# Flamingo gated block on one core: maxima of two jobs together in every other step

## Chip, cores and metric

The kernel runs on one core of a Trainium2 chip. The metric is the device time of one execution in microseconds (us), lower is better.

## What is computed

x has shape (4, 512, 512), the context (4, 1601, 512). Masking is causal at the end of the 1601 keys; the feed-forward part quantizes rows and weights to fp8 steps, with 512 inner and 1408 hidden columns. In short:

```python
def block(x, ctx):
    x = x + tanh(g_xattn) * mha(layernorm(x), ctx, ctx)      # 16 heads of 32
    return x + tanh(g_ffn) * ffn(layernorm(x))

def mha(q, k, v):
    scores = einsum('bhqd,bhkd->bhqk', qh, kh) / sqrt(32)
    scores = where(causal, scores, -10000.0)
    return einsum('bhqk,bhkd->bhqd', softmax(scores), vh)

def ffn(x):                                # scale_x: per row max / 448
    qx, sx, sc = reorder_quantize(x, up_index)
    t = silu(qlinear(qx, w_gate)) * qlinear(qx, w_up)
    return qlinear(reorder_quantize(t), w_down)
```

## The kernel before, in words

**Groups and steps.** Attention goes in 16 groups gg (4 batches times 4 groups of 4 heads), each in 26 steps u: two pairs of heads, and 13 tiles of 128 keys for each (`STEPS`, L47). Step numbers run on as at = 26 gg + u. In a step TensorE computes, for two heads, the scores of one key tile against the 512 queries (`scores`, L867: four matmuls over 97 rows, with mask matmuls L889 in the last tiles), ScalarE takes the exponentials (`exps`, L648), and TensorE multiplies those of two steps ago with the values (`values`, L892; fp32). Each head's scores have one PSUM bank (0 and 1), so a step's scores wait for the exponentials of the step before; banks 2 and 3 gather the output.

**Maxima.** Softmax needs each row's maximum ahead of the exponentials. It is computed a group ahead: 26 jobs for the next group (`chunks`, L53), each up to 512 keys by 128 queries for two heads. `max_turn` (L816) does two matmuls over 32 rows each (L826) into two PSUM banks, and where the causal edge falls into the chunk four mask matmuls (L831); `max_reduce` (L1131, reduction L1137) takes the maxima on VectorE. Jobs 4 to 7 and 12 of each half of 13 have a mask; 4 to 7 are narrower. `max_job_at` gives one job to every step, `AHEAD` = 6 steps early. `max_finish` (L1139) makes the row shifts in step 20; `shift_turn` (L835) transposes them in step 23, and ScalarE copies them (L628).

**Bank pairs.** Everything else that passes through PSUM takes one of two bank pairs, 4-5 and 6-7, in turn, in the order in which jobs are numbered (`numbered`, L125). `free_slot` (L783) makes TensorE wait until the job before in that pair has been read. Jobs are: maxima, staged transposes, the turn of the output, the suffix, the shift, the weights, and the feed-forward products.

**Staging.** Keys and queries for the group after next are transposed by `stage_turn` (L798; keys L813, queries L805) in steps 10, 13 and 19; ScalarE makes the high half (`stage_high`, L605), VectorE the low half (`stage_low`, L1124, L1128), and SP's queue then copies them into place (`put_heads`, L353). SP's key loads wait for the transposes.

**Output.** `out_copy` (L642) copies a pair's output in steps 2 and 15, `out_turn` (L858) transposes it in steps 4 and 17, `join_out` (L1158) joins and divides it on VectorE, `add_update` (L473) adds it on POOL. `suffix_turn` (L843) and `suffix_weigh` (L1150) do the sums of masked values in step 8.

**Weights.** In the steps from 1 to 96 the weights are quantized in 26 jobs: 4 every 7 steps, then 22 every 3 steps. VectorE takes statistics (L1054) in a job's first step and the exponent, rounder and sum (L1033, L1037, L1044) in its third, POOL subtracts (`weight_quant`, L432) in the fourth, and TensorE turns them (`weight_turn`, L954) in the fifth.

**Feed-forward.** A tile of 128 rows runs over 27 steps, from step 15 of each group from group 4 on: statistics and rounding of the rows (16, 18), `rows_turn` (L910) in 20, the gate and up products (`up_turn`, L918, L928) in steps 22, 24, 0 and 2, VectorE's scaling (`gate_scaled`, L1213) in the same steps, `gate_up` on POOL (L450, L454) a step later, `hidden_chunk` on VectorE (L1221, L1227) in 25, 1, 3 and 5, hidden statistics in 5, ScalarE's scaling (L703, L704) in 6 and 7, VectorE's rounding (L1040, L1044) in 7 and 8, `hidden_turn` (L933) in 12, and `down_turn` (L943, L951) in 14. The last four tiles and part of the one before come after the groups.

**Order.** Nothing is planned at run time: each engine's list is written out by the loops over `at` below, with semaphore waits. Within a step TensorE does staging, output turn, suffix, maxima, shift, scores, values, feed-forward, weights; VectorE finish, staging, join, suffix, maxima, statistics, feed-forward, weights.

```python
                if turned_at(at) is not None:
                    out_turn(pe, turned_at(at))
                if gg < GALL and u == SUF_AT:
                    suffix_turn(pe, gg)
                if max_job_at(at) is not None:
                    max_turn(pe, *max_job_at(at))
```

Of the kernel before, what the change touches and what calls it, by code (L numbers as in the profile page):

```python
# [5 lines left out]
def flamingo_gated_block(nc, x_d, ctx_d, gx_d, gf_d, wg_d, wu_d, wd_d, didx_d, out_d):  # L6
# [16 lines left out]
    GALL = B * NG  # L23
    NEAR = SK - S
    NT = (SK + P - 1) // P
# [20 lines left out]
    PAIRS = GH // 2  # L46
    STEPS = PAIRS * NT  # L47
# [16 lines left out]

    AHEAD = 6

    def max_job_at(at):

        gg, j = divmod(at + AHEAD, STEPS)
        return (gg + 1, j) if gg + 1 < GALL else None  # L70

    STAGE_AT, SUMS_AT, SUF_AT, FINISH_AT, MT_AT = {10: 1, 13: 2, 19: 0}, 6, 8, STEPS - AHEAD, 23
    NORM_AT, X_STATS_AT, OUT_STATS_AT = (8, 9, 14, 16), (12, 13, 14, 15), (6, 7, 8, 9)
    PARTS = (1, 2, 0)
    LAST = GALL * STEPS
# [37 lines left out]
    def weight_turn_at(j):  # L113
        return weight_base(j) + (6 if j < DC else 4)

    def turned_at(at):

        pp, rest = divmod(at - 4, NT)
        return pp - 1 if rest == 0 and 1 <= pp <= GALL * PAIRS else None

    banks, before_in_bank, latest, dve_count, act_count = {}, {}, {}, {}, {}

# [20 lines left out]
        numbered("max", 1, j)  # L145
    for at in range(END):
        gg, u = divmod(at, STEPS)
        if gg + 2 < GALL and u in STAGE_AT:
            numbered("stage", gg + 2, STAGE_AT[u])
        if turned_at(at) is not None:  # L150
            numbered("turn", turned_at(at))
        if gg < GALL and u == SUF_AT:
            numbered("suf", gg)
        if max_job_at(at) is not None:
            numbered("max", *max_job_at(at))
        if gg + 1 < GALL and u == MT_AT:
            numbered("shift", gg + 1)
        for n, k in tiles_at(at):
            if k == ROWS_AT:
                numbered("rows", n)  # L160
            if k in UP_AT:
                numbered("up", n, UP_AT.index(k))
            if k == HIDDEN_AT:
                numbered("hidden", n)
            if k == DOWN_AT:
                numbered("down", n)
        for j in range(NJ):
            if at == weight_turn_at(j):
                numbered("weight", j)
# [12 lines left out]
    with ExitStack() as ctx:  # L182
# [459 lines left out]
        def out_copy(act, pp):  # L642
            act.wait_ge(pv_done, 2 * (pp + 1) * NT)
            if pp >= 1:
                act.wait_ge(o_tr, pp)
            nc.scalar.copy(oT[0:64 + VW, :], ps[0:64 + VW, 2 + pp % 2, :]).then_inc(o_ev, 1)
# [71 lines left out]
        def _(act):  # L718
# [13 lines left out]
            for at in range(END):  # L732
                gg, u = divmod(at, STEPS)
                if gg + 2 < GALL and u in STAGE_AT:
                    stage_high(act, gg + 2, STAGE_AT[u])
                if gg < GALL:
                    exps(act, gg, u)
                if turned_at(at + 2) is not None:
                    out_copy(act, turned_at(at + 2))
                if gg + 1 < GALL and u == MT_AT:  # L740
                    shift_copy(act, gg + 1)
                    masked_weight(act, gg + 1)
                    put_shift(act, gg + 1)
                if gg + 2 < GALL and u in NORM_AT:
                    norm_cols(act, gg + 2, [NORM_AT.index(u)])
                for n, k in tiles_at(at):
                    if k == 0:
                        norm_rows(act, n)
                    if k == 2:
                        scale_rows(act, n)  # L750
                    if k == ROWS_AT:
                        turn_rows(act, n)
                    if k in UP_AT:
                        take_up(act, n, UP_AT.index(k))
                    if k - 1 in UP_AT:
                        bend_gate(act, n, UP_AT.index(k - 1))
                    if k in (17, 18):
                        scale_hidden(act, n, k - 17)
                    if k == HIDDEN_AT:
                        turn_hidden(act, n)  # L760
                for j in range(NJ):
                    if at == weight_turn_at(j):
                        weight_keep(act, j)
                    if at == weight_base(j) + 1:
                        weight_scale(act, j)
# [200 lines left out]
        def _(pe):  # L966
# [12 lines left out]
            pe.wait_ge(gate_th, 1)  # L979
            for at in range(END):  # L980
                gg, u = divmod(at, STEPS)
                if gg + 2 < GALL and u in STAGE_AT:
                    stage_turn(pe, gg + 2, STAGE_AT[u])
                if turned_at(at) is not None:
                    out_turn(pe, turned_at(at))
                if gg < GALL and u == SUF_AT:
                    suffix_turn(pe, gg)
                if max_job_at(at) is not None:
                    max_turn(pe, *max_job_at(at))
                if gg + 1 < GALL and u == MT_AT:  # L990
                    shift_turn(pe, gg + 1)
                if gg < GALL:
# [266 lines left out]
        def _(dve):  # L1259
# [18 lines left out]
            for at in range(END):  # L1278
                gg, u = divmod(at, STEPS)
                if gg + 1 < GALL and u == FINISH_AT:  # L1280
                    max_finish(dve, s, gg + 1)
                if gg + 2 < GALL and u in STAGE_AT:
                    stage_low(dve, gg + 2, STAGE_AT[u])
                if turned_at(at) is not None:
                    join_out(dve, s, turned_at(at))
                if gg < GALL and u == SUF_AT:
                    suffix_weigh(dve, gg)
                if max_job_at(at) is not None:
                    max_reduce(dve, *max_job_at(at))
                if NG <= gg < GALL and gg % NG == 0:  # L1290
                    if u in OUT_STATS_AT:
                        out_stats(dve, s, gg // NG - 1, OUT_STATS_AT.index(u))
# [83 lines left out]
```

## Time and profile before

| what | value |
|---|---|
| median of 3 runs | 1105.18 us (1104.02 to 1105.2) |
| the profiled execution | 1104.15 us, its span 1102.4 us |
| mean granted TensorE clock | 0.963 |
| TensorE / VectorE / ScalarE / POOL busy | 87% / 76% / 62% / 29% |

The span runs from the first to the last instruction; all times in the rows count from its start. PE is TensorE's matmuls, PEld its weight loads, DVE is VectorE, ACT ScalarE. In a timeline row stand the start, the duration, the engine, the line, the operation with its operands, and how many are merged; in brackets, the idle time before it and what ended it. Group 2 lies at 187 to 248 us, group 6 at 427 to 485.5, group 7 at 485.5 to 544. Matmul ends are modelled, so matmuls are best compared by their starts.

### The profile page before, as it was taken

How to read it: one execution, taken by the hardware profiler on the slowest of the kernel's cores; microseconds unless marked ns; L12 is line 12 of the kernel's file. 1: busy time of each engine (PE TensorE's matmuls, PEld its weight loads, DVE VectorE, ACT ScalarE, POOL GpSimd, SP SyncE). 2: the span in 40 equal slices, each digit the busy share in tenths (PEclk: the TensorE clock that was granted, in tenths of full speed). 3: DMA queues.
4: the chain of work that ended last, by engine and by line, in shares of the span. 5: the costliest groups of instructions: out<-in, count | busy, mean ns of one | idle time of the engine just before them, and what ended most of it. 6: DMA issues, size and time to landing. Idle time of an engine off the chain costs nothing.

```text
span 1102.4 us, 21027 instructions
## 1 busy us (share of the span) xinstructions
PE 954.4 (87%) x7706; PEld 395.7 (36%) x7706; DVE 842.9 (76%) x1414; ACT 687.7 (62%) x1391; POOL 314.3 (29%) x336
## 2 busy tenths in 40 slices
PE   4588789988899999999989999999989999985574
PEld 2223333333333433343433333343434343432441
DVE  7777788888778787777787878687877777545875
ACT  2156566777657666767666767676666766774532
POOL 3011334434101323132232324141323132434222
PEclk9998898999899999999999999999999999998777
DMA  7962422232484312122941221216912020000000
GB/s 151 131 201 60 109 83 59 70 97 69 104 115 75 84 40 60 41 60 78 135 77 45 64 70 31 70 31 136 123 41 61 10 61 11 1 11 11 1 21 19
DMA packets 157230, 74.87 MB, mean 68 GB/s; under 512 B 111096, under 2 KB 142920, under 8 KB 157128
## 3 DMA queue, kind: packets, MB, share of 16 engines
q1 hardware_dynamic: 155240, 67.70, 28.7%
q0 software_dynamic: 1760, 5.77, 1.8%
q8 instruction: 61, 1.00, 0.4%
q14 instruction: 41, 0.34, 0.1%
q10 hardware_dynamic: 128, 0.07, 0.0%
HBM read 43.28 MB, written 4.19 MB: 43 GB/s over the span
## 4 chain that ended last, share of the span: by engine, by line
PE 43%; DVE 38%; issue 11%; ACT 5%; POOL 3%; DVEq 0%; POOLq 0%; ACTq 0%
DVE mch L1137 18%; PE ps L907 13%; PE ps L883 8%; PE ps L928 6%; PE ps L826 5%; PE ps L951 4%; DVE ff L1044 2%; PE ps L831 2%; ACT pr L656 2%; DVE ff L1040 1%; DVE ff L1213 1%; DVE upd L1180 1%; DVE cmb L1170 1%; PE ps L889 1%; POOL t_T L437 1%
## 5 line engine op out<-in xcount | busy, mean ns | idle before, releaser
L656 ACT ACTIVATE pr<-ps 128x512 f32<-128x512 f32 (+4 forms) x832 | 396.6, 530 | 195.5 <-PE ps L883 106.2
L1137 DVE TENSOR_REDUCE mch<-ps 128x2 f32<-128x1024 f32 (+4 forms) x416 | 432.3, 1055 | 58.7 <-PE ps L826 26.8
L907 PE MATMUL ps<-pr,vf 128*33 128x512 f32 (+4 forms) x1664 | 379.7, 536 | 0.3 <-ACT pr L656 0.3
L883 PE MATMUL ps<-qst,kst 97*64 97x512 f16 (+4 forms) x1600 | 250.0, 370 | 10.6 <-ACT pr L656 8.3
L826 PE MATMUL ps<-kTh,qTh 32*128 32x512 f16 (+4 forms) x832 | 155.1, 371 | 56.4 <-DVE mch L1137 39.1
L826 PEld LDWEIGHTS ps<-kTh,qTh 32*128 32x128 f16 x832 | 39.4, 91 | 269.0 <-DVE mch L1137 111.0
L883 PEld LDWEIGHTS ps<-qst,kst 97*64 97x64 f16 (+1 forms) x1600 | 77.3, 111 | 99.4 <-ACT pr L656 62.9
L907 PEld LDWEIGHTS ps<-pr,vf 128*33 128x33 f32 (+1 forms) x1664 | 86.5, 112 | 57.1 <-issue 4.4
L1213 DVE SCALAR_TENSOR_TENSOR ff<-ps,scs,wsb 128x352 f32<-128x352 f32 x56 | 32.5, 583 | 54.8 <-PE ps L928 54.8
L466 POOL TENSOR_TENSOR t_q<-ff 128x768 bf16<-128x768 f32 (+1 forms) x24 | 40.2, 1677 | 88.0 <-DVE ff L1044 88.0
L928 PE MATMUL ps<-wgu,t_T 128*64 128x352 bf16 x768 | 65.3, 312 | 0.0
L1128 DVE TENSOR_TENSOR kTl<-ps,kTh 128x1024 f16<-128x1024 f32 (+1 forms) x32 | 31.6, 991 | 41.2 <-ACT kTh L612 41.0
L889 PE MATMUL ps<-maskT,idb 128*64 128x128 bf16 (+2 forms) x576 | 61.5, 213 | 0.0
L450 POOL TENSOR_TENSOR ff<-ff,wsb 128x352 f32<-128x352 f32 x48 | 46.2, 962 | 52.6 <-DVE ff L1213 50.0
L1044 DVE TENSOR_TENSOR ff<-ff 128x512 f32<-128x512 f32 (+3 forms) x66 | 56.7, 860 | 5.2 <-ACT ff L704 0.5
L471 POOL TENSOR_TENSOR xs<-xs,ff 128x512 f32<-128x512 f32 x14 | 18.1, 1293 | 135.8 <-DVE ff L1255 135.8
L928 PEld LDWEIGHTS ps<-wgu,t_T 128*64 128x64 bf16 x768 | 43.7, 110 | 33.4 <-issue 21.3
L684 ACT ACTIVATE ff<-ps,scs 128x352 f32<-128x352 f32 x48 | 26.6, 553 | 43.0 <-PE ps L928 43.0
L454 POOL TENSOR_TENSOR ff<-ff 128x352 f32<-128x352 f32 x48 | 51.7, 1076 | 3.8
L478 POOL TENSOR_TENSOR xs<-xs,upd 128x256 f32<-128x256 f32 x32 | 23.6, 737 | 101.3 <-DVE upd L1180 101.3
L505 POOL TENSOR_TENSOR cw<-w,count 128x16 f32<-128x16 f32 x16 | 3.9, 246 | 165.0 <-ACT w L639 165.0
L831 PE MATMUL ps<-idb,maskT 128*64 128x128 bf16 (+2 forms) x640 | 47.1, 230 | 0.0
(155 smaller groups left out, 1192.6 us busy)
## 6 DMA issues: line engine op xcount, KB each, us to landing
kst<-kTh SPq DMA_DIRECT2D x128, 100.1 KB, 2.2
ksrc<-in_ctx SPq DMA_DIRECT2D x16, 768.0 KB
vf<-in_ctx SPq DMA_DIRECT2D x48, 256.0 KB, 5.4
kst<-kTl SPq DMA_DIRECT2D x64, 100.1 KB, 2.4
xs<-in_x SPq DMA_DIRECT2D x16, 256.0 KB, 4.1
qst<-qTh SPq DMA_DIRECT2D x128, 32.0 KB, 2.5
near<-in_ctx SPq DMA_DIRECT2D x4, 1024.0 KB, 6.9
out<-xs SPq DMA_DIRECT2D x16, 256.0 KB, 2.0
```

Source lines behind the costliest of these rows:

```text
L450: nc.gpsimd.tensor_tensor(t_u[e][:, cols], t_u[e][:, cols], wsb[:, I + c * CW:I + (c + 1) * CW], ALU.mult).then_inc(gated, 1)
L454: nc.gpsimd.tensor_tensor(t_u[e][:, cols], t_u[e][:, cols], t_g[e][:, cols], ALU.mult).then_inc(gu_ready, 1)
L656: nc.scalar.activation(pr[0:kn, n % NP, q0:S], ps[0:kn, j, q0:S], ACT.Exp, scale=SCALE).then_inc(ex_done, 1)
L826: last = nc.tensor.matmul(slot(job)[:, 512 * i:512 * i + k1 - k0], qTh[rows, gg % 2, qt * P:(qt + 1) * P], kTh[rows, gg % 2, k0:k1], start ...
L831: last = nc.tensor.matmul(slot(job)[a:e, 512 * i + lo - k0:512 * i + hi - k0], maskT[:, a:e], idb[:, lo - d0:hi - d0], start=False, stop=True)
L883: last = nc.tensor.matmul(ps[a:e, j, q0:S], kst[s][0:ST, r, k0 + a:k0 + e], qst[s][0:ST, r, q0:S], start=True, stop=(t < DT))
L889: last = nc.tensor.matmul(ps[a:e, j, q0:q0 + n_m], idb[:, a:e], maskT[:, m0:m0 + n_m], start=False, stop=True)
L907: nc.tensor.matmul(ps[64 * j:64 * j + VW, 2 + pp % 2, q0:S], vf[0:kn, t, h, :], pr[0:kn, n % NP, q0:S], start=(t == 0), stop=(t == NT - 1) ...
L928: last = nc.tensor.matmul(ps[a:e, bank(job) + side, 0:CW], qxT[:, k, a:e], wgu[:, k, side * I + c * CW:side * I + (c + 1) * CW], start=(k ...
L951: last = nc.tensor.matmul(ps[a:e, bank(job), :], qtT[:, c, a:e], wdn[:, c, :], start=(c == 0), stop=(c == IT - 1))
L1044: return nc.vector.tensor_tensor(v, v, m, ALU.add)
L1137: nc.vector.tensor_reduce(mch[:, qt, 2 * hp:2 * hp + 2, c], both[:, :, 0:k1 - k0], AX.X, ALU.max).then_inc(dve_free, 1)
```

## The change

In every even step TensorE and VectorE now do two jobs of maxima (those of this step and the next), ahead of everything else of the step but VectorE's finish; odd steps have none. The staged transpose of step 10 moves to 11, the suffix from 8 to 9, and the output's turn, join and addition from 4 to 5 (in the groups; after the last one it stays at 4). The numbering of the bank pairs follows. The copies of the output stay in steps 2 and 15.

```diff
-    def max_job_at(at):
-
-        gg, j = divmod(at + AHEAD, STEPS)
-        return (gg + 1, j) if gg + 1 < GALL else None
-
-    STAGE_AT, SUMS_AT, SUF_AT, FINISH_AT, MT_AT = {10: 1, 13: 2, 19: 0}, 6, 8, STEPS - AHEAD, 23
+    def max_jobs_at(at):
+
+        both = [divmod(one + AHEAD, STEPS) for one in (at, at + 1)] if at % 2 == 0 else []
+        return [(gg + 1, j) for gg, j in both if gg + 1 < GALL]
+
+    STAGE_AT, SUMS_AT, SUF_AT, FINISH_AT, MT_AT = {11: 1, 13: 2, 19: 0}, 6, 9, STEPS - AHEAD, 23
+    TURN_AT, COPY_AT = {5: 1, 17: 0}, {2: 1, 15: 0}
...
+    def pair_at(at, steps):
+
+        gg, u = divmod(at, STEPS)
+        return PAIRS * gg - steps[u] if u in steps and PAIRS * gg - steps[u] >= 0 and (gg < GALL or steps[u]) else None
+
     def turned_at(at):
-
-        pp, rest = divmod(at - 4, NT)
-        return pp - 1 if rest == 0 and 1 <= pp <= GALL * PAIRS else None
+        return pair_at(at, TURN_AT if at < LAST else {4: 1})
...
     for at in range(END):
         gg, u = divmod(at, STEPS)
+        for job in max_jobs_at(at):
+            numbered("max", *job)
...
-        if max_job_at(at) is not None:
-            numbered("max", *max_job_at(at))
...
-                if turned_at(at + 2) is not None:
-                    out_copy(act, turned_at(at + 2))
+                if pair_at(at, COPY_AT) is not None:
+                    out_copy(act, pair_at(at, COPY_AT))
...
                 gg, u = divmod(at, STEPS)
+                for job in max_jobs_at(at):
+                    max_turn(pe, *job)
                 if gg + 2 < GALL and u in STAGE_AT:
                     stage_turn(pe, gg + 2, STAGE_AT[u])
...
-                if max_job_at(at) is not None:
-                    max_turn(pe, *max_job_at(at))
...
                     max_finish(dve, s, gg + 1)
+                for job in max_jobs_at(at):
+                    max_reduce(dve, *job)
                 if gg + 2 < GALL and u in STAGE_AT:
                     stage_low(dve, gg + 2, STAGE_AT[u])
...
-                if max_job_at(at) is not None:
-                    max_reduce(dve, *max_job_at(at))
```

## Rows read from the trace of the kernel before

**Rows 1.** The page: busy time by engine, and the chain that ended last.

```profile
PE 954.4 (87%) x7706; PEld 395.7 (36%) x7706; DVE 842.9 (76%) x1414; ACT 687.7 (62%) x1391; POOL 314.3 (29%) x336
...
PE 43%; DVE 38%; issue 11%; ACT 5%; POOL 3%; DVEq 0%; POOLq 0%; ACTq 0%
...
DVE mch L1137 18%; PE ps L907 13%; PE ps L883 8%; PE ps L928 6%; PE ps L826 5%; PE ps L951 4%; DVE ff L1044 2%; PE ps L831 2%; ACT pr L656 2%; DVE ff L1040 1%; DVE ff L1213 1%; DVE upd L1180 1%; DVE cmb L1170 1%; PE ps L889 1%; POOL t_T L437 1%
```

**Rows 2.** Windows, groups 2 and 6: us, busy PE, PEld, DVE, ACT, POOL; clock.

```profile
187.00:248.00 61.00, 53.47 (x423) 21.45 (x423) 53.35 (x98) 43.89 (x99) 22.42 (x23) 1.00 0.30 82
...
427.00:485.50 58.50, 55.70 (x474) 22.61 (x472) 45.38 (x73) 40.23 (x82) 16.80 (x19) 1.00 0.19 48
```

**Rows 3.** Timeline, TensorE and ScalarE, a plain step of group 7: start, duration, line.

```profile
496.01 0.39 PE L826 MATMUL ps<-kTh,qTh 32*128 32x512 f16 x2
...
497.75 0.39 PE L826 MATMUL ps<-kTh,qTh 32*128 32x512 f16 x2
...
496.78 1.09 ACT L656 ACTIVATE pr<-ps 128x512 f32<-128x512 f32 x2 [0.65 <-PE ps L883]
```

**Rows 4.** Timeline, a step of group 15, without maxima.

```profile
978.73 0.60 PE L883 MATMUL ps<-qst,kst 97*64 97x512 f16 x4
...
980.02 0.68 PE L883 MATMUL ps<-qst,kst 97*64 97x512 f16 x4
```

**Rows 5.** Timeline, maxima in the prologue, TensorE at 1.2 GHz.

```profile
25.10 1.03 PE L826 MATMUL ps<-kTh,qTh 32*128 32x512 f16 x4 [0.51 <-DVE mch L1137]
...
28.16 0.61 PE L826 MATMUL ps<-kTh,qTh 32*128 32x512 f16 x2 [0.52 <-DVE mch L1137]
```

**Rows 6.** Timeline, group 7: up products, and what VectorE and POOL do around them.

```profile
482.82 1.36 PE L928 MATMUL ps<-wgu,t_T 128*64 128x352 bf16 x16
...
486.59 1.36 PE L928 MATMUL ps<-wgu,t_T 128*64 128x352 bf16 x16
...
490.77 1.36 PE L928 MATMUL ps<-wgu,t_T 128*64 128x352 bf16 x16
...
487.99 0.58 DVE L1213 SCALAR_TENSOR_TENSOR ff<-ps,scs,wsb 128x352 f32<-128x352 f32 x1 [0.53 <-PE ps L928]
...
488.69 1.24 DVE L1221 SCALAR_TENSOR_TENSOR ff<-ff 128x352 f32<-128x352 f32 x1
...
490.40 1.22 DVE L1137 TENSOR_REDUCE mch<-ps 128x2 f32<-128x1024 f32 x1
...
493.80 0.52 DVE L1221 SCALAR_TENSOR_TENSOR ff<-ff 128x352 f32<-128x352 f32 x1
...
488.62 0.93 POOL L450 TENSOR_TENSOR ff<-ff,wsb 128x352 f32<-128x352 f32 x1 [1.66 <-DVE ff L1213]
...
493.81 1.29 POOL L454 TENSOR_TENSOR ff<-ff 128x352 f32<-128x352 f32 x1
```

**Rows 7.** Timeline of TensorE, group 7, steps 21 and 23.

```profile
532.60 0.39 PE L826 MATMUL ps<-kTh,qTh 32*128 32x512 f16 x2 [0.94 <-DVE mch L1137]
...
538.16 0.38 PE L840 MATMUL ps<-idh,m 128*4 128x128 f16 x4 [0.37 <-DVE ff L1213]
```

**Rows 8.** Timeline of TensorE, group 7: steps 10 to 15.

```profile
506.56 1.09 PE L813 MATMUL ps<-idf,ksrc 128*128 128x128 f32 x8
...
510.02 0.36 PE L826 MATMUL ps<-kTh,qTh 32*128 32x449 f16 x2
...
511.60 0.26 PE L826 MATMUL ps<-kTh,qTh 32*128 32x193 f16 x2
...
514.93 0.31 PE L826 MATMUL ps<-kTh,qTh 32*128 32x321 f16 x2 [0.70 <-ACT t_T L714]
...
519.70 0.39 PE L826 MATMUL ps<-kTh,qTh 32*128 32x512 f16 x2
```

**Rows 9.** Timeline of VectorE, group 2: reductions after a weight's turn.

```profile
207.05 1.23 DVE L1137 TENSOR_REDUCE mch<-ps 128x2 f32<-128x1024 f32 x1 [0.67 <-PE ps L831]
...
214.31 1.23 DVE L1137 TENSOR_REDUCE mch<-ps 128x2 f32<-128x1024 f32 x1 [0.66 <-PE ps L826]
```

## The prediction

> **What bounds the kernel now.** I read the page first [rows 1]: TensorE is busy for 87% of the span and VectorE for 76%, and the chain that ended last lies 43% on TensorE and 38% on VectorE, with the reduction of the maxima alone at 18%. No engine bounds alone; they hand the chain to each other. The table of stretches [rows 2] says where. In a group of the weight phase (groups 0 to 3) TensorE and VectorE are each busy for about 53.4 of 61.0 us: both idle over 7 us, so waits on each other cost there. In a group of the feed-forward phase (groups 5 to 13, 58.5 us where no statistics fall in) TensorE is busy for 55.7 and VectorE for 45.4: TensorE nearly bounds, and 2.8 us of it are waits.
>
> The timeline gives the price of a step. With a job of maxima, step to step is 497.75 - 496.01 = 1.74 us [rows 3]. In group 15, which has no such jobs, score to score is 980.02 - 978.73 = 1.29 [rows 4]. So a job costs 0.45 us of TensorE. Its two matmuls run side by side. In the prologue, at the 1.2 GHz clock, four in a row took 1.03 us and two 0.61 [rows 5]: a second pair behind the first adds 0.42, so an estimated 0.21 at 2.4 GHz. The other 0.24 is what the engine pays around a job.
>
> **The change, part by part.** All is summed against the profiled execution, 1104.15 us (span 1102.4, 1.75 around it; the median shown is 1105.18).
>
> 1. Joining two jobs. Two cost 0.90 now and 0.45 + 0.21 = 0.66 joined, 0.24 less. In the odd step the two exponentials (1.09 us [rows 3]) and their hand-over barely fit into 1.29 us: the scores there run 0.68 instead of 0.60 [rows 4]. I take 0.20 a pair. It holds for 8 of the 13 pairs of a group; in the other five the first job ends in mask matmuls, and TensorE goes back and forth as before. So 1.6 us a group, if nothing new waits.
> The 0.24 is the row's. The Trainium skill (TensorEngine Tiling (Array Packing), Key Properties) says that a change of tiling mode, not of the tile, drains TensorE; by that rule every pair with a bare first job saves, as I have it, and the trace agrees in its 0.24 around a job that changes from 32 rows to 97 and back. It gives no other sum.
>
> 2. New waits in the feed-forward phase, stretch by stretch, from durations of the rows.
> (a) From the end of the down product (step 15) to the third up product (step 24). Now TensorE waits 0.94 before step 21 (532.60) and 0.37 at step 23 (538.16) [rows 7], together 1.3. Lined up from the durations of this stretch, VectorE's list in the changed order is the same work, but the staged query part, the finish of the maxima and the first reduction of step 20 come one after another: the second job of step 20 waits 0.6 for the staged part, the turn of the rows after it 0.1, step 23 nothing. The second job of step 18 waits 0.3 for the joined output, which sits behind two reductions and the row statistics. That is 1.0 of waits for 1.3. Four pairs here save 0.20 each, of which the ends of steps take back a part: -0.85.
> (b) From the up product of step 24 to that of step 2: 482.82 to 490.77, 7.95 us [rows 6]. Now a product takes the bank pair of a job a step back; then it takes that of the first job of its own step, and VectorE does a hidden chunk before that reduction. So the chain is serial: 1.40 to VectorE's scaling (486.59 to 487.99), 0.50 for it, a chunk, one reduction of 1.15 (0.75 in step 0, where it is narrow). The chunk took 1.28 + 0.43 = 1.71 (488.69 to 490.40) with POOL's multiply started 0.07 ahead of it at 488.62, and about 1.0 where it started 0.01 ahead of POOL (493.80 against 493.81): its first instruction is 1.24 or 0.52 [rows 6]. In the changed kernel no reduction stands between scaling and chunk, so the chunk starts 0.50 after the scaling's start, POOL 0.63 (487.99 to 488.62): VectorE is first, and I take 1.0. Steps of the chain: 1.40 + 0.50 + 1.0 + 0.75 = 3.7 and 4.1 (4.2 with the exponentials), against 3.77 and 4.18 now: 0. If the chunks keep what they take now (1.71, and an estimated 0.3 less for the one before), it is +1.0.
> (c) Step 3 to 12. VectorE's list from the scaling of step 2 is 0.5, a chunk 1.0, two reductions 2.3, the join 1.3, a chunk and statistics 1.6, two reductions 2.3, the first hidden rounding 1.5, one reduction 1.15: 11.7 us until the suffix may take its banks, against some 11.2 of TensorE's steps. So the suffix, moved from step 8 to 9, waits 0.5; before it the second job of step 8 waits 0.5 and its scores 0.3, for exponentials that stand behind the hidden rounding on ScalarE. Three pairs save 0.20 each, and the present wait for a reduction behind the staged transpose goes: -0.2.
> (d) Step 12 to the end of the down product: 511.60 to 519.70, 8.1 us. The staged transpose takes 3.46 us from its start to the job that reuses its banks (506.56 to 510.02 [rows 8]), and TensorE has some 2.55 to put in between (itself 1.09, the narrow scores of step 11 0.3, its values 0.86, the first job of step 12 0.3), so 12's second job waits 0.9. The wait of 0.70 for the hidden copy (514.93) becomes one of 0.8 for the second staged part [rows 8]. With both masked jobs now ahead of one step's scores: +1.0.
> Sum of a group: -0.85 + 0 - 0.2 + 1.0 = 0, so 0 for the nine, between -5 (these waits half as long) and +13 (chunks as now, and waits half as long again).
>
> 3. The weight phase, 22 jobs of 3 steps each. VectorE waits 0.67 and 0.66 us behind each weight's turn (207.05, 214.31) because the job after it needs the reduction done just before it: TensorE can't start it earlier, and VectorE has nothing else to do [rows 9]. Two reductions back to back, with the next pair two steps off, remove this. Against it, a weight's turn on an even step waits for the first reduction of that step, and TensorE has little slack. Ends: nothing gained, and 22 x 0.67 = 14.7. I take half, 0.35 each: -8.
>
> 4. Group 0, group 4 and the half group 14 have no such coupling in most of their steps and keep the saving in part: -1.5, -1.5, and 0 for 14, which has no jobs from step 20 on. The turn of the output moves from step 4 to 5 and POOL's addition with it, past nothing else on POOL; the copies stay. SP's loads of keys and near values wait for the staged and suffix transposes, which end a step later, but are needed most of a group later. All this: 0, hidden by 1.3 us of scores and values; uncovered, the turn costs about 0.5. The tail and the prologue are untouched: 0.
>
> Sum: 0 - 8 - 3 = -11, so 1093 us.
>
> **Rivals.**
> *Slower: the bank pair of the same step.* The up products of steps 0 and 2 wait for a reduction that stands behind a hidden chunk of up to 1.71 us [rows 6]. For it: the rows show that price in every group, and the wait at step 12 is new. It decides if VectorE does not get ahead of POOL, and if the weight turns on even steps wait as long as they now gain. Price: 9 x 1.0 for the chunks, 9 x 0.4 for waits half as long again, nothing from the weights, and the 3 of item 4 kept: +10, 1114 us. The kernel is slower by over 0.2% where nine groups lose over 5 us more than the weights give.
> The Trainium skill (SBUF, "Who interferes with whom") says that a VectorE instruction with two SBUF inputs and a GpSimd one exclude each other, and whoever is first keeps the port: by this rule (b) comes to 0, and the trace agrees with 1.24 against 0.52 us; it would hold for any order, so if VectorE is second the rule itself gives this rival.
> *Nothing moves.* TensorE's savings fall into waits everywhere, and the lateness of the reductions in both phases cancels: 1104 to 1106. Against it: the waits of the rows are short and many, and seldom cancel to the microsecond over 16 groups.
> *Faster still.* The weight phase gives 0.67 a job and the groups 0.5 each: 1104 - 15 - 3 - 4.5 = 1082.
> That the change does nothing of what it says is excluded by the diff: the orders on three engines differ.
>
> **How the numbers follow.** Forecast (1093) 0.48, slower 0.26, nothing moves 0.12, faster still 0.14. 0.2%, about what a measurement of this kernel can tell from no change, is 2.2 us. Faster 0.62, same 0.12, slower 0.26. Range: from 1083, with the weights near their upper end, to 1113, just short of the slower rival's full price. The forecast's own range is 1085 to 1101.
>
> **What would show it.** Even steps with four 32-row matmuls in about 0.6 us before the scores, and bare odd steps of about 1.3. In the weight phase the reductions come in twos and VectorE's 0.67 behind a weight is gone: group 2 at 58.5 us or less instead of 61. A feed-forward group at 58 to 59, with the chunks of steps 25 and 1 at 0.52 each, a wait of about 0.9 at the second job of step 12, and waits below 0.4 before the up products. Wrong if those chunks still take 1 us or more, if waits of 0.6 stand before the up products of steps 0 and 2 (a group near 59.5), or if the weight phase keeps its 61 us.

## The result, and the profile after

The changed kernel takes 1116.28 us (median of 4 runs, 1115.59 to 1118.67); the kernel before, run beside it, takes 1104.61 (4 runs, 1104.02 to 1105.2). The ratio is 1.0108 [1.0096, 1.0121]: slower, where 1093 was forecast; the range ended at 1113. The profiled execution took 1116.02 us, 11.9 more than that of before.

The page of the changed kernel (kernel.py has two lines more ahead of everything below L70, so L1137 of before is L1139 here, L826 is L828, and so on): busy time by engine, the chain that ended last, and the group of the maxima's matmuls.

```profile
span 1114.3 us, 21033 instructions
...
PE 950.1 (85%) x7706; PEld 396.7 (36%) x7706; DVE 839.2 (75%) x1414; ACT 681.1 (61%) x1391; POOL 318.5 (29%) x336
...
PE 44%; DVE 36%; issue 9%; ACT 7%; POOL 3%; DVEq 0%; POOLq 0%; ACTq 0%
...
L828 PE MATMUL ps<-kTh,qTh 32*128 32x512 f16 (+4 forms) x832 | 143.2, 369 | 52.7 <-DVE kTl L1130 21.5
```

The number of matmuls is the same, and TensorE and VectorE are both *less* busy than before [rows 1], by 4.3 and 3.7 us, while the span grew by 11.9. So the engines had less to do, and more than that went into waits. Not all of the 4.3 is the change's own: 3.1 of it lie in groups 0 to 3, where the granted clocks of the two profiled executions differ (below). What the maxima wait for most has changed too: the staged keys (kTl) now stand where before a reduction stood.

Where it went. Group lengths, from the start of the values in step 2 of a group to the same point of the next (of group 15, to its last values), in the two traces:

| part | before us | after us | change | forecast |
|---|---|---|---|---|
| prologue, to step 2 of group 0 | 63.6 | 64.0 | +0.4 | 0 |
| groups 0 to 3 (weights) | 66.2, 67.3, 61.7, 59.4 | 67.0, 66.4, 62.7, 59.6 | +1.1 | -9.5 |
| group 4 | 53.8 | 54.0 | +0.2 | -1.5 |
| groups 5 to 13 (feed-forward) | 531.8; 58.5 in groups 6, 7, 10, 11 | 540.4; 59.2 in the same | +8.5 | 0 |
| groups 14, 15 | 51.5, 48.7 | 53.0, 49.9 | +2.7 | 0 |
| the rest | 98.3 | 97.4 | -0.9 | 0 |

Of the nine feed-forward groups, seven are 0.7 to 0.9 longer. Group 5 is longer by 1.2 and group 12 by 2.0, and no experiment looked into that.

Windows of groups 0 to 3 as a whole, before and changed. The columns are those of [rows 2].

```profile
63.57:318.21 254.64, 221.63 (x1659) 85.98 (x1656) 204.04 (x338) 166.10 (x360) 73.03 (x69) 0.95 0.34 86
```

```profile
63.96:319.70 255.74, 218.57 (x1658) 85.82 (x1656) 204.30 (x338) 165.51 (x360) 73.38 (x69) 0.96 0.34 85
```

The mean granted clock over these groups is 0.95 before and 0.96 in the changed kernel, so each profiled execution had stretches at 1.2 GHz here. The changed kernel had slightly fewer of them and took 1.1 us more all the same.

Windows of the changed kernel: group 6 and the one behind it, then the stretch of group 2 in [rows 2].

```profile
430.00:489.20 59.20, 55.46 (x472) 22.71 (x470) 44.55 (x73) 39.64 (x81) 17.12 (x19) 1.00 0.19 47
491.90:551.10 59.20, 55.45 (x472) 22.72 (x470) 44.55 (x73) 39.59 (x82) 17.14 (x18) 1.00 0.48 94
187.00:248.00 61.00, 53.49 (x420) 20.99 (x419) 51.45 (x96) 43.87 (x99) 21.21 (x24) 1.00 0.30 80
```

A feed-forward group takes 59.2 for 58.5 us, with TensorE busy for 55.46 instead of 55.70 and the clock at its upper level in both. The work of TensorE shrank by 0.24; the waits grew by 0.9. The timeline of TensorE in group 7 of the changed kernel shows each of them:

```profile
494.40 1.39 PE L930 MATMUL ps<-wgu,t_T 128*64 128x352 bf16 x16
...
500.86 0.39 PE L828 MATMUL ps<-kTh,qTh 32*128 32x512 f16 x2
...
501.68 0.62 PE L885 MATMUL ps<-qst,kst 97*64 97x512 f16 x4
...
505.09 0.39 PE L828 MATMUL ps<-kTh,qTh 32*128 32x512 f16 x2 [0.24 <-DVE mch L1139]
...
507.75 1.08 PE L854 MATMUL ps<-near,later 128*64 128x512 f32 x4 [0.57 <-DVE mch L1139]
...
514.95 0.26 PE L828 MATMUL ps<-kTh,qTh 32*128 32x193 f16 x2
...
516.23 0.31 PE L828 MATMUL ps<-kTh,qTh 32*128 32x321 f16 x2 [0.79 <-DVE kTl L1130]
...
520.96 0.39 PE L828 MATMUL ps<-kTh,qTh 32*128 32x512 f16 x2 [0.84 <-DVE kTl L1130]
...
521.85 2.54 PE L953 MATMUL ps<-wdn,t_T 128*64 128x512 bf16 x22
...
530.02 0.39 PE L828 MATMUL ps<-kTh,qTh 32*128 32x512 f16 x2 [0.17 <-DVE cmb L1172]
...
534.77 0.39 PE L828 MATMUL ps<-kTh,qTh 32*128 32x512 f16 x2 [0.47 <-DVE qTl L1130]
...
537.09 0.40 PE L917 MATMUL ps<-idb,t_q 128*128 128x128 bf16 x4 [0.52 <-DVE mch L1139]
...
545.70 1.36 PE L930 MATMUL ps<-wgu,t_T 128*64 128x352 bf16 x16
```

Seven waits, 3.6 us together. Before there were four, 2.7 us, in the table of TensorE's waits in group 6 of the kernel before (in all, times, the longest; the first line is the 0.94 of [rows 7] and one of 0.61 behind the staged transpose of step 10):

```profile
PE ps L826 <- DVE mch L1137: 1.6, 2, 0.9
PE ps L826 <- ACT t_T L714: 0.7, 1, 0.7
PE ps L840 <- DVE ff L1213: 0.4, 1, 0.4
```

What VectorE does behind the up product of step 0, step 2 and step 24 in the changed kernel, to be set against [rows 6]:

```profile
492.14 0.52 DVE L1223 SCALAR_TENSOR_TENSOR ff<-ff 128x352 f32<-128x352 f32 x1
...
496.33 0.52 DVE L1223 SCALAR_TENSOR_TENSOR ff<-ff 128x352 f32<-128x352 f32 x1
...
547.60 0.52 DVE L1223 SCALAR_TENSOR_TENSOR ff<-ff 128x352 f32<-128x352 f32 x1
```

And POOL beside the first of them:

```profile
492.27 1.18 POOL L452 TENSOR_TENSOR ff<-ff,wsb 128x352 f32<-128x352 f32 x1 [1.61 <-DVE ff L1215]
```

VectorE starts 0.13 us ahead of POOL and its instruction takes 0.52 us, where it took 1.24 behind POOL. No wait stands before an up product.

### The profile page after: what moved, and what is told of

It reads as the page before. It is cut to its first block, busy times and chain, and to the rows that moved or that the text cites. A ratio compares the mean times of both kernels' runs of the same rounds, so it can differ in the third digit from the quotient of the medians.

```text
span 1114.3 us, 21033 instructions
## 1 busy us (share of the span) xinstructions
PE 950.1 (85%) x7706; PEld 396.7 (36%) x7706; DVE 839.2 (75%) x1414; ACT 681.1 (61%) x1391; POOL 318.5 (29%) x336
## 4 chain that ended last, share of the span: by engine, by line
PE 44%; DVE 36%; issue 9%; ACT 7%; POOL 3%; DVEq 0%; POOLq 0%; ACTq 0%
DVE mch L1139 17%; PE ps L909 13%; PE ps L885 7%; PE ps L930 6%; PE ps L828 5%; PE ps L953 4%; DVE kTl L1130 2%; DVE ff L1046 2%; ACT kTh L614 2%; PE ps L833 2%; ACT pr L658 2%; PE ps L815 2%; PE ps L854 1%; DVE ff L1042 1%; PE ps L891 1%
## 5 line engine op out<-in xcount | busy, mean ns | idle before, releaser
L1139 DVE TENSOR_REDUCE mch<-ps 128x2 f32<-128x1024 f32 (+4 forms) x416 | 422.7, 1056 | 80.8 <-PE ps L828 46.7
L885 PE MATMUL ps<-qst,kst 97*64 97x512 f16 (+4 forms) x1600 | 249.7, 368 | 13.9 <-ACT pr L658 10.6
L828 PE MATMUL ps<-kTh,qTh 32*128 32x512 f16 (+4 forms) x832 | 143.2, 369 | 52.7 <-DVE kTl L1130 21.5
L828 PEld LDWEIGHTS ps<-kTh,qTh 32*128 32x128 f16 x832 | 35.5, 92 | 216.6 <-issue 63.0
L452 POOL TENSOR_TENSOR ff<-ff,wsb 128x352 f32<-128x352 f32 x48 | 53.5, 1115 | 55.4 <-DVE ff L1215 52.8
L480 POOL TENSOR_TENSOR xs<-xs,upd 128x256 f32<-128x256 f32 x32 | 27.2, 850 | 129.5 <-DVE upd L1182 129.5
L891 PE MATMUL ps<-maskT,idb 128*64 128x128 bf16 (+2 forms) x576 | 61.6, 214 | 0.0
L456 POOL TENSOR_TENSOR ff<-ff 128x352 f32<-128x352 f32 x48 | 44.7, 932 | 3.8
```

Of the source, the lines that this page charges most:

```text
L452: nc.gpsimd.tensor_tensor(t_u[e][:, cols], t_u[e][:, cols], wsb[:, I + c * CW:I + (c + 1) * CW], ALU.mult).then_inc(gated, 1)
L456: nc.gpsimd.tensor_tensor(t_u[e][:, cols], t_u[e][:, cols], t_g[e][:, cols], ALU.mult).then_inc(gu_ready, 1)
L828: last = nc.tensor.matmul(slot(job)[:, 512 * i:512 * i + k1 - k0], qTh[rows, gg % 2, qt * P:(qt + 1) * P], kTh[rows, gg % 2, k0:k1], start ...
L885: last = nc.tensor.matmul(ps[a:e, j, q0:S], kst[s][0:ST, r, k0 + a:k0 + e], qst[s][0:ST, r, q0:S], start=True, stop=(t < DT))
L891: last = nc.tensor.matmul(ps[a:e, j, q0:q0 + n_m], idb[:, a:e], maskT[:, m0:m0 + n_m], start=False, stop=True)
L1139: nc.vector.tensor_reduce(mch[:, qt, 2 * hp:2 * hp + 2, c], both[:, :, 0:k1 - k0], AX.X, ALU.max).then_inc(dve_free, 1)
```

## The experiments

Each ran in three rounds against the kernel before, on the same chip as that. Experiments 1 to 4, 5 to 8, 9 to 12 and 13 to 14 each had a chip of their own, and the kernel before took 1104.9, 1105.0, 1105.9 and 1105.1 us on them. "Group" is a feed-forward group without statistics (6, 7, 10, 11): 58.5 before, 59.2 with the change. Lengths and waits are those of the profiled execution. Single jobs means the jobs of maxima one to a step, as before.

**1. The pairs alone, the turns and transposes left in even steps.** Against the changed kernel:

```diff
-    STAGE_AT, SUMS_AT, SUF_AT, ... = {11: 1, 13: 2, 19: 0}, 6, 9, ...
-    TURN_AT, COPY_AT = {5: 1, 17: 0}, {2: 1, 15: 0}
+    STAGE_AT, SUMS_AT, SUF_AT, ... = {10: 1, 13: 2, 19: 0}, 6, 8, ...
+    TURN_AT, COPY_AT = {4: 1, 17: 0}, {2: 1, 15: 0}
```

> Two jobs of maxima ahead of every even step, as in the change, but the staged transpose stays in step 10, the suffix in 8 and the output's turn in 4. Theory A (the loss lies in the joining: its saving on TensorE is much smaller than the 0.20 us a pair of the forecast, and reductions in twos hold up what stands behind them): 1110 to 1120 us, as slow as the whole change. Rival B (the joining gains as forecast, and the three moved operations cost): 1095 to 1104 us.

1154.0 us, ratio 1.0445 [1.0424, 1.0465]; a group of 61.6 to 63.2. The timeline of TensorE of this kernel says why:

```profile
520.87 0.55 PE L866 MATMUL ps<-idf,oT 97*128 97x97 f32 x4 [1.11 <-DVE mch L1139]
...
530.32 1.08 PE L854 MATMUL ps<-near,later 128*64 128x512 f32 x4 [1.97 <-DVE mch L1139]
...
536.41 1.09 PE L815 MATMUL ps<-idf,ksrc 128*128 128x128 f32 x8 [0.90 <-DVE mch L1139]
```

The turn of the output (L866), the suffix (L854) and the staged transpose (L815) each take the bank pair of the first of the two jobs just issued, and wait for its reduction: 4 us a group. The pairs need the moves.

**2. The moves alone, single jobs.**

```diff
+        for job in single_jobs_at(at):      # behind the turns and the suffix, as before
+            numbered("max", *job)
```

(the same in TensorE's and VectorE's loops; `max_jobs_at` gives nothing)

> One job of maxima in every step as in the kernel before; only the staged transpose (10 to 11), the suffix (8 to 9) and the output's turn (4 to 5) are moved. Theory A: 1102 to 1107 us, no change. Rival B: 1110 to 1118 us, nearly the whole loss.

1119.42, 1.0132 [1.0107, 1.0157]; a group of 60.1, which is 1.6 over before. The forecast put nothing on what the moves uncover. The timeline of TensorE of this kernel (its lines are shifted by 12):

```profile
503.45 0.41 PE L895 MATMUL ps<-qst,kst 97*64 97x512 f16 x2 [0.76 <-ACT pr L668]
...
513.90 0.26 PE L838 MATMUL ps<-kTh,qTh 32*128 32x193 f16 x2 [0.80 <-DVE kTl L1142]
```

The first is the scores of step 8. Before, the suffix (1.65 us, L852 and L854) stood ahead of them and covered the exponentials of step 7, which sit behind the hidden layer's work on ScalarE. Moved to step 9, it covers them no longer.

**3 and 4. Pairs in groups 0 to 3 alone, and from group 4 on alone, the moves everywhere.** `max_jobs_at` returns nothing unless `at < 4 * STEPS` (3) or `at >= 4 * STEPS` (4), and the single jobs take over elsewhere.

> The three moves everywhere; joined jobs only in groups 0 to 3 (the weight phase), single jobs in the old place in a step from group 4 on. From the traces the groups 0 to 3 of the changed kernel are together 1.1 us longer than before. Theory A: the moves alone plus 0 to 2 us, 1104 to 1109. Rival C (the weight phase gains the forecast 8 us from joining and the moves hide it): 6 to 8 us less than the moves alone.

> The three moves everywhere; joined jobs only from group 4 on. From the traces nearly all of the loss (0.75 us in each of nine feed-forward groups, 1.5 in group 14, 1.1 in group 15) lies there. Theory A: 1112 to 1117 us, the moves alone plus about 10. Rival B: equal to the moves alone within 2 us.

3: 1124.33, 1.0175 [1.0155, 1.0196], groups 0 to 3 together 257.3 us. 4: 1117.45, 1.0112 [1.0087, 1.0136], groups 0 to 3 255.1, a feed-forward group 59.2. Groups 0 to 3 have the same code in experiments 2 and 4 and took 251.9 and 255.1 there, so that about 3 us are not to be read from one profile. Their windows, 2 and then 4:

```profile
63.59:315.51 251.92, 218.91 (x1659) 85.77 (x1657) 204.72 (x338) 166.27 (x360) 73.13 (x69) 0.96 0.35 88
```

```profile
63.03:318.13 255.10, 220.50 (x1660) 85.14 (x1658) 205.06 (x339) 166.19 (x360) 73.16 (x69) 0.95 0.36 88
```

The granted clock is 0.96 and 0.95, and TensorE is busy for 1.6 us more at the lower one, so a part of the 3 us goes with the clock. The pairs give the weight phase nothing: 1124.33 against 1119.42 with the moves alone, and they give a feed-forward group 0.9 (60.1 to 59.2).

**5. The change with the staged transpose back in step 10** (`STAGE_AT = {10: 1, ...}`).

> The changed kernel with one thing undone: the first staged transpose is back in step 10, behind a pair of jobs. Pairs alone showed it waiting 0.9 us there for the first reduction of the pair, with a wait of 0.8 still at the second job of step 12. Theory (what takes a bank pair right behind two joined jobs waits for the first reduction): 0.3 to 0.7 us a group more than the changed kernel, 1119 to 1126 us. Rival (the move to step 11 is what costs): 1100 to 1110.

1126.14, 1.0208 [1.018, 1.0237], a group of 59.8. The transpose waits 0.9 for a reduction; what it brings earlier, the staged keys, still keeps the job behind it waiting 0.8.

**6. Single jobs, the staged transpose alone moved to 11.**

> Single jobs in every step as in the kernel before, only the staged transpose moved from 10 to 11; suffix and turn in their old places. Moves alone lost 1.6 us a feed-forward group; its timeline shows 0.8 waited at step 12 for the staged part and 1.0 at step 8 for exponentials that the suffix no longer covers. Theory (both carry it, the suffix more): 1106 to 1112 us. Rival (the staging carries all): 1117 to 1121.

1109.1, 1.0027 [1.0013, 1.0042], a group of 58.6: this move costs 0.1. The ten executions fall in two heaps, three at 1104.4 to 1105.0 and seven at 1108.7 to 1110.2. The profiled one is of the upper heap, and its groups 0 to 3 took 257.3 us against 254.6 before; what parts the heaps was not looked into.

**7. The change with the suffix in step 7** (`SUF_AT = 7`), where it would cover other exponentials.

> The changed kernel with the suffix in step 7 instead of 9: an odd step, so it is not right behind a pair, and it covers the exponentials that stand behind ScalarE's hidden scaling in steps 7 and 8. Theory (the cover is worth what it hid): 0.6 to 1.2 us a group less than the changed kernel, 1104 to 1110 us. Rival (VectorE is the bound from step 5 to 9, and where the suffix stands does not matter): 1115 to 1118.

1118.74, 1.0134 [1.0102, 1.0166], a group of 59.2 as before the edit. The theory that cover comes back fell: the suffix now waits 0.8 for the reduction of step 6's first job.

**8. The change with the second job of steps 12, 14 and 20 behind the step's scores and values on TensorE.** The order on VectorE and the banks stay.

```diff
+    LATE_AT = (12, 14, 20)
...
-                for job in max_jobs_at(at):
+                late = u in LATE_AT
+                for job in max_jobs_at(at)[0:1 if late else 2]:
                     max_turn(pe, *job)
...
                     values(pe, (at - LAG) // STEPS, (at - LAG) % STEPS)
+                for job in max_jobs_at(at)[1 if late else 2:]:
+                    max_turn(pe, *job)
```

> The changed kernel, but in steps 12, 14 and 20 TensorE does the second job of the pair behind that step's scores and values; banks and VectorE's order are the same. The timeline of the changed kernel shows 0.79, 0.84 and 0.47 us waited there for the staged parts. Theory (waits for the bank pair, which scores and values can cover): 1.0 to 1.8 us a group less, less 0.2 a job for the extra switch: 1101 to 1109 us. Rival (VectorE, which then gets the reduction later, bounds): 1114 to 1118.

1113.45, 1.0079 [1.0063, 1.0096], a group of 58.5. The first lines of the table of TensorE's waits of this kernel in a feed-forward group (L918 is the rows' turn, L855 the suffix):

```profile
PE ps L918 <- DVE mch L1143: 1.1, 1, 1.1
PE ps L855 <- DVE mch L1143: 0.6, 1, 0.6
```

The three waits for staged parts (2.1 us in the changed kernel) are gone; the scores and values fill them. The rows' turn waits 1.1 instead of 0.52, as its bank comes free later. Net -0.7 a group: groups 5 to 13 took 532.4 us, as the kernel before (531.8). The whole kernel gained less, 2.8 us in the medians; its five executions spread from 1108.47 to 1116.43, and the profiled one is the fastest of them.

**9. All second jobs late** (`LATE_AT = range(0, 26, 2)`).

> As the run with the second job behind scores and values, but in every even step: no two jobs are joined on TensorE any more, though VectorE still reduces in twos. It prices the joining. Forecast's term (0.20 us for 8 of 13 pairs): 1.6 us a group more than the run with three late jobs, of which three pairs were apart already, so about 1.2 us, 60 us a group. Rival (joining saves little, since step 2's scores wait for exponentials anyway and masked firsts pay twice): 58.5 to 59.0 us a group.

1140.12, 1.0317 [1.0284, 1.035], a group of 60.5, 2.0 over experiment 8: waits 1.2 more, among them 1.0 for exponentials, and the rest in TensorE's own time, since no two jobs stand side by side. The windows of group 10 of experiments 2, 8 and 9:

```profile
673.00:733.10 60.10, 55.88 (x472) 22.70 (x470) 46.06 (x73) 40.21 (x83) 16.93 (x19) 1.00 0.19 47
```

```profile
671.00:729.50 58.50, 55.91 (x472) 22.86 (x470) 44.61 (x73) 39.65 (x83) 17.17 (x19) 1.00 0.19 50
```

```profile
690.00:750.50 60.50, 56.68 (x472) 22.95 (x470) 45.20 (x73) 39.69 (x83) 17.17 (x18) 1.00 0.19 48
```

Taking the last ten pairs apart cost 0.77 us of TensorE's busy time. Not all of it need be the joining: the kernel before joins no jobs either and is busy for 55.70. Late placement pays only where the job would wait.

**10. Weight statistics ahead of the two reductions in even steps**, to separate the wait for ScalarE in groups 0 to 3 from the order on VectorE.

```diff
+                for j in range(NJ):
+                    if at == weight_base(j) and at % 2 == 0:
+                        weight_stats(dve, s, j)
                 for job in max_jobs_at(at):
                     max_reduce(dve, *job)
...
-                    if at == base:
+                    if at == base and at % 2:
                         weight_stats(dve, s, j)
```

> The changed kernel, but where a weight's statistics fall in an even step, VectorE does them ahead of the two reductions. In the changed kernel VectorE waited 6.4 us in 128 for ScalarE's scaling of a weight, where the kernel before waited 0.6. Theory (statistics behind two reductions make the scaling late, and the weight phase pays): groups 0 to 3 together 3 to 6 us less than the changed kernel, 1110 to 1113 us. Rival (the wait goes to the bank pair, as reductions come later): no change in groups 0 to 3.

1131.29, 1.0234 [1.0204, 1.0264]; groups 0 to 3 take 271 us. The theory fell: VectorE's wait for ScalarE stays at 6.4 us in two groups, and the reductions, now later, cost TensorE waits of 2.3 to 2.8 us at each kind of transpose.

**11. Pairs in odd steps, turns and transposes in even ones** (`AHEAD = 5`, staging in 10, 14, 18, the suffix in 8, turns in 4 and 18).

> Pairs of jobs in odd steps, five steps ahead, everything else that takes a bank pair in even steps (staging 10, 14, 18, suffix 8, turn 4 and 18; the feed-forward products and turns are there already). Theory (nothing then stands right behind a pair, the suffix keeps its cover at step 8): 1094 to 1104 us. Rival (the staging at 10 and the finish a step later, at 21, give new waits): 1108 to 1120 us.

1177.99, 1.063 [1.0587, 1.0674], a group of 63.5 to 64.7. Worse, with new waits at the staged transposes (1.6) and for the hidden scaling (1.3); that the jobs are a step less ahead is the likely reason, which no run took by itself. The theory behind it fell.

**12. The kernel before, with the single jobs of steps 10, 13 and 21 behind scores and values.** This takes experiment 8's finding to the kernel before: its jobs with a wait are put behind work that needs no free bank.

```diff
+    LATE_AT = (10, 13, 21)
...
-                if max_job_at(at) is not None:
+                if max_job_at(at) is not None and u not in LATE_AT:
                     max_turn(pe, *max_job_at(at))
...
                     values(pe, (at - LAG) // STEPS, (at - LAG) % STEPS)
+                if max_job_at(at) is not None and u in LATE_AT:
+                    max_turn(pe, *max_job_at(at))
```

> The kernel before with single jobs in every step; in steps 10, 13 and 21 TensorE does the job behind that step's scores and values. Its rows show 0.61, 0.70 and 0.94 us waited there for a bank pair. Theory (a wait for a bank pair can be covered by work that needs none): 1.0 to 2.0 us a feed-forward group less, 1084 to 1095 us. Rival (VectorE's chain takes the wait over): 1101 to 1106 us.

1092.3 (1090.78 to 1093.28) against 1105.89, ratio 0.9878 [0.9849, 0.9906], a group of 57.2. This beats both kernels. Timeline of TensorE of this kernel, the staged transpose, the late job of step 10 and the job behind it:

```profile
675.69 1.09 PE L814 MATMUL ps<-idf,ksrc 128*128 128x128 f32 x8
...
678.09 0.39 PE L827 MATMUL ps<-kTh,qTh 32*128 32x512 f16 x2
679.15 0.36 PE L827 MATMUL ps<-kTh,qTh 32*128 32x449 f16 x2 [0.67 <-DVE kTl L1131]
```

The late job itself no longer waits (0.61 before), but the next one, of step 11, now comes right behind it and waits for the staged keys.

**13. Single jobs, the suffix alone moved to 9.**

> Single jobs in every step as in the kernel before, only the suffix moved from 8 to 9. The three moves together cost 1.6 us a feed-forward group, the staging alone 0.1. Theory (the suffix covered the exponentials that stand behind ScalarE's hidden scaling; its timeline showed 0.8 waited and scores stretched by 0.2): 59.3 to 60.1 us a group, 1110 to 1119 us. Rival (the moves only cost together, or the turn carries it): 58.5 to 58.8 us a group, 1104 to 1108.

1114.52, 1.0092 [1.0075, 1.0108], a group of 59.6 (+1.1), with the wait of 0.8 for exponentials back in the table. Most of the 1.6 of experiment 2 is this one move; the staged transpose has 0.1, and the turn has what is left, which no run took by itself.

**14. Experiment 12 with the jobs of steps 11 and 14 late as well** (`LATE_AT = (10, 11, 13, 14, 21)`).

> Single jobs, those of steps 10, 11, 13, 14 and 21 behind that step's scores and values. The version with 10, 13 and 21 took 57.2 us a group, with 0.67 and 0.69 still waited in steps 11 and 14 for the low halves of the staged keys. Theory (those two waits can be covered as well): 0.6 to 1.3 us a group less, 1079 to 1087 us. Rival (VectorE's reductions then come too late for the next jobs): 1090 to 1097.

1092.93, 0.9896 [0.988, 0.9913]; a group of 56.8. All of TensorE's waits in one group of this kernel:

```profile
PE ps L884 <- ACT pr L657: 0.4, 1, 0.4
PE ps L841 <- DVE ff L1216: 0.4, 1, 0.4
```

Of the 2.7 us of before, 0.8 are left. The whole time is that of experiment 12: groups 0 to 3 took 258.6 instead of 253.9, more than the nine groups gave (2.8). The granted clock there was 0.93 instead of 0.96 and TensorE busy for 225.2 instead of 217.8 us, so a part of this loss goes with the clock and not with the order.

**What the runs say together.** Pairs alone cost 49 us, moves alone 14.5, both 11.7. The pairs need the moves, and the moves are not free: 1.6 us a feed-forward group. Given the moves, the pairs give 0.9 a group back. The net, +8.5 in groups 5 to 13 (+0.7 in a group without statistics) and +2.7 in groups 14 and 15, is nearly all of the loss.

## Why the prediction was wrong, point by point

Of the 23 us between forecast and measurement, 10.6 lie in groups 0 to 3, 1.7 in group 4, 8.5 in groups 5 to 13 and 2.7 in groups 14 and 15.

**The saving of a joined pair (item 1) was mis-sized: 1.6 us a group forecast, 0.2 measured.** This is the step that failed in the feed-forward groups. The 0.2 is TensorE's busy time against before (55.70 to 55.46), so it is net of what the moves cost TensorE; against the moves alone it is 0.4 (55.88 to 55.46), and experiment 9 puts at most 0.8 on the ten pairs that it takes apart. None comes near 1.6. Where a bare pair is followed by a bare odd step, the size nearly held; such places in the changed kernel's timeline of TensorE lie in group 0 (67.91 to 71.23) and in group 4:

```profile
318.71 0.61 PE L828 MATMUL ps<-kTh,qTh 32*128 32x512 f16 x4
...
320.56 0.68 PE L885 MATMUL ps<-qst,kst 97*64 97x512 f16 x4
...
322.03 0.61 PE L828 MATMUL ps<-kTh,qTh 32*128 32x512 f16 x4
```

In both, two steps take 3.32 us against 2 x 1.74 [rows 3], 0.16 saved where I took 0.20. It has two halves: joined jobs stand 0.54 us ahead of the scores instead of 2 x 0.32, and values are followed by scores after 0.86 instead of by 32-row matmuls after 0.96; the rest goes back in the stretched scores. What I did not weigh is how few pairs can have both. In group 7 only five of the 13 pairs run side by side (I took eight): three second jobs wait (steps 8, 18, 20) and five pairs begin with a masked or cut job. Four of the five joined ones have a turn or transpose in the odd step, at which the second half is lost, so that they save 0.10; behind the fifth, in step 2, stands an up product. And a masked first job makes the pair dearer: 500.86 to 501.68 is 0.82 us, where two jobs apart took 0.32 and 0.40 in the trace of before. The estimate from the prologue held: a second pair of matmuls adds 0.22 (0.54 less 0.32) where 0.21 was taken. The prediction calls the prologue's clock 1.2 GHz, though the granted clock of before reads 1.00 there; in the changed kernel it reads 0.50, and the same two matmuls take 0.61 us in both. I had read 0.24 a pair from a step with bare scores on both sides [rows 4]; the very moves that the pairs need put something else on one side.

**The waits of the feed-forward groups (item 2) were nearly right.** Eight were forecast, 4.0 us together; seven came, 3.6. At the second job of step 12 I had 0.9 and 0.79 was measured, at step 14 0.8 and 0.84, at the suffix 0.5 and 0.57, at step 20 0.6 and 0.47, at step 18 0.3 and 0.17, at step 8 0.5 and 0.24, at the turn of the rows 0.1 and 0.52. The 0.3 for the exponentials in step 8 did not come in the changed kernel, though it did in those with single jobs (0.76). By stretch, from the rows above and [rows 6, 8]: (c) 494.40 to 514.95 is 20.55 us, before 20.83: -0.28, forecast -0.2. (d) 514.95 to 521.85 is 6.90; before, step 12 (511.60) to the start of the down product (517.23) 5.63: +1.27, forecast +1.0. (a) 521.85 to 545.70 is 23.85; before, 517.23 to the up product of step 24 (541.31), 24.08: -0.23, forecast -0.85. The waits in (a) are 1.16 now and 1.31 before, which leaves 0.1 for four pairs that I had at 0.20 each. Waits aside, (c) shrank by 0.48, near the 0.6 of its three pairs, but (a) by 0.1 instead of 0.8, and (d), where two pairs begin with a masked job, grew by 0.3. That is where the saving is missing. The forecast for (c) has a slip as well: its own terms, 1.3 of new waits less 0.6 for the pairs and less the 0.61 that goes, make +0.1 and not -0.2, which is 2.7 us over nine groups.

**The up products and the hidden chunks (item 2b) came as forecast.** From the up product of step 24 to that of step 2 is 7.9 us (545.70 to 494.40 + 59.2) against 7.95. All three chunks read 0.52 us, VectorE first, POOL's multiply at 1.18 us instead of 0.93. So the rule of the Trainium skill that I weighed against the row (SBUF, "Who interferes with whom") gave the right sign, and the trace agrees again with 0.52 against 1.24.

**The weight phase (item 3) gave nothing where I had -8.** Group 2, which was to fall by 2.5 us or more, went from 61.7 to 62.7. I took VectorE's 0.67 behind each weight's turn [rows 9] as time that the coupling cost, and priced none of what takes its place but a weight turn's wait at an unknown size. The tables of waits over two groups of the weight phase, first TensorE's of the changed kernel (the largest lines that bear on this):

```profile
PE ps L963 <- DVE mch L1139: 2.9, 4, 1.1
PE ps L828 <- ACT wsb L597: 2.9, 7, 0.5
PE ps L828 <- DVE kTl L1130: 2.2, 3, 1.2
...
PE ps L807 <- DVE mch L1139: 1.4, 1, 1.4
```

TensorE's of before:

```profile
PE ps L826 <- DVE mch L1137: 6.2, 9, 1.3
PE ps L883 <- ACT pr L656: 2.5, 4, 0.9
...
PE ps L826 <- ACT wsb L595: 0.5, 1, 0.5
```

VectorE's, changed and before:

```profile
DVE ff L1035 <- ACT ff L584: 6.4, 5, 2.0
DVE mch L1139 <- PE ps L828: 3.5, 2, 2.9
```

```profile
DVE ff L1033 <- ACT ff L582: 0.6, 1, 0.6
```

The wait that I aimed at is gone: 6.2 us of maxima waiting for a reduction became 0 in the changed kernel's table. Three others took its place. The weight's turn waits for the first reduction (2.9), the job behind it for ScalarE's copy of the weight scales (2.9 for 0.5), and VectorE, which reaches the weight statistics earlier in some steps, waits there for ScalarE's scaling (6.4 for 0.6). In all TensorE waits about 16.0 us in the two groups against 16.9: exchanged, not removed. As one profile can differ from the next by 3 us here, +1.1 reads as no gain, not as a loss. Experiment 10 tried to take the last of them away by order on VectorE, and could not. That ScalarE is what bounds these groups with the pairs is the reading which these tables suggest; no run took a load off ScalarE to show it.

**The moves (item 4) were costed at nothing, and were not.** I named the scores and values that hide the turn, but priced the suffix only for its new wait, and not for what it had covered in step 8. Experiments 2, 6 and 13 show 1.6, 0.1 and 1.1 us a group. In the changed kernel two jobs stand ahead of the scores of step 8 and, as I read it, fill that hole, so the cost no longer shows there as a wait. The -1.5 each for groups 0 and 4 stayed out as well (+0.8 and +0.2). Groups 14 and 15, forecast at 0, cost +1.5 and +1.2. That is the moves again: with the moves alone (experiment 2) they take 52.9 and 49.9 us, where the changed kernel takes 53.0 and 49.9.

**The rivals.** The slower one gave 1114, near the 1116.28 measured, but not by its mechanism: its nine microseconds of waiting up products did not occur. Its second half, weight turns that wait as long as they gain, did. *Nothing moves* had TensorE's savings fall into waits; in the feed-forward groups most of the saving was never there. No rival had the saving of a pair itself as the thing that fails, though the whole forecast for the groups leaned on it. The range missed by 3 us for that reason: its upper end had longer waits in it, and never a smaller saving.

## What to carry to other kernels

- Measure the price of a mode or tile switch between the neighbours that it will have *after* the change. Joining two small jobs saved 0.16 us between bare steps and 0.10 or nothing beside a transpose or a mask.
- A moved operation takes its cover with it. Ask what waits were hidden behind it in the old place (here exponentials, 1.1 us a group), and what stands directly behind two joined jobs that share a rotation of banks (here waits of 0.9 to 1.97).
- Where a job waits for its bank in an in-order queue, put it behind work of the same step that needs no bank, before regrouping anything: three such jobs moved in the kernel before gave 13.6 us, where the regrouping was forecast to give 11. Put late where it would not wait, a job costs time (experiment 9).
- Where the granted clock changes from run to run, as in groups 0 to 3 here, compare it before reading a microsecond or two out of two profiles.

## What was not expected

The sizes do not add: +49 and +14.5 us for the two halves, +11.7 for both. TensorE became less busy by 4.3 us and the kernel slower by 11.7. Same code in groups 0 to 3 took 251.9 and 255.1 us in two kernels that differ only later. The profiled execution of the changed kernel shows a mean granted clock of 0.944, against 0.963 before. Nearly the whole difference comes from the prologue: from 20 to 62 us the record reads 0.50 in one and 1.00 in the other, though the same matmuls take the same time in both and the prologue 64.0 and 63.6 us. From 320 to 960 us it is 1.00 in both, and there lie the feed-forward groups, so the clock does not carry the loss.
